# Attention's steps for 64 images: a loop over pairs of images written out

## The edit

The loop over pairs of images in `over_steps`, which all five engines' programs use, becomes a Python loop that runs while the program is built. The same two steps are then in the program 29 times, with `j` a plain number: the awaited values that came from the loop's register are constants, and so are image numbers, addresses in DRAM and the result of `isinstance(..., int)` tests. The order of work on each engine is the same. The loops over expert chunks stay.

```diff
             step(At(0, 0), True, True, False, False)
             step(At(0, 1), True, True, True, False)
             last = IMAGES // 2 - 1
-            with eng.Fori(1, last - 1) as j:
+            for j in range(1, last - 1):
                 for par in (0, 1):
                     step(At(j, par), True, True, True, True)
             step(At(last - 1, 0), True, True, True, True)
```

## What the kernel has to compute

```python
h = patchify(x, 16) @ W.T + b                         # (64, 196, 192)
# attention on _layernorm(h)
xn = layernorm(x, ln_w)
Q = xn[:, None] * W_qk[None, :, None, :]              # 12 heads, full width 192
attn = softmax(where(causal, Q @ Q.T / sqrt(192), -inf))
out = (attn @ (xn - mean(wte, axis=0))) / arange(1, S + 1)
h = h + out.reshape(B, S, 12 * 192) @ W_o.T
# experts on _layernorm(h)
probs = softmax(x @ gate_w.T); top_p, top_i = top_k(probs, 2)
buf[expert, place] = x                                # places beyond the capacity are dropped
z = rmsnorm(2 * buf) * norm_w
y = buf + (silu(z @ w1.T) * (z @ w3.T)) @ w2.T
h = h + sum over both experts of weight * y
```

## The kernel as it stood

| | |
|---|---|
| median of 3 runs | 3935.37 us (3930.55 to 3935.44) |
| profiled execution, its own time | 3948.49 us |
| its span in the trace | 3946.7 us |
| granted TensorE clock, mean | 0.967 |
| instructions | 114125 |
| TensorE matmul busy | 3531.4 us (89%) |
| VectorE busy | 2914.9 us (74%) |
| ScalarE busy | 2704.1 us (69%) |
| GpSimd busy | 2231.8 us (57%) |
| instruction queues | 5.19 MB and 1.48 MB in 498 packets |

### Profiler output for the unedited kernel

One profiled execution on the slowest core, in us unless ns is written; L12 is line 12 of the kernel. 1 busy time (PEld: TensorE's weight loads), 2 busy tenths in 40 slices (PEclk: granted clock), 3 DMA queues, 4 the chain that ended last, 5 costly groups with the idle time before them and its releaser, 6 DMA issues.

```text
span 3946.7 us, 114125 instructions
## 1 busy us (share of the span) xinstructions
PE 3531.4 (89%) x34976; PEld 2998.7 (76%) x34976; DVE 2914.9 (74%) x10920; ACT 2704.1 (69%) x8224; POOL 2231.8 (57%) x4063
## 2 busy tenths in 40 slices
PE   4489999999999999999999999999979999999994
PEld 2278888888888888888888888889846666666663
DVE  4469999988999999998899898989944444444431
ACT  1158888878888888887788888878735455455542
POOL 0036566665665656665566566656646666566664
PEclk8689999999999999999999999999989999999997
DMA  6682112112121111211212112111023333333334
GB/s 196 221 296 66 45 35 52 35 40 47 35 52 35 42 45 35 52 35 37 49 35 48 39 35 52 35 36 38 16 48 64 60 58 60 58 64 60 61 54 123
DMA packets 209004, 245.99 MB, mean 62 GB/s; under 512 B 37897, under 2 KB 188346, under 8 KB 204666
## 3 DMA queue, kind: packets, MB, share of 16 engines
q1 hardware_dynamic: 155258, 195.48, 17.9%
q0 software_dynamic: 53248, 43.84, 7.7%
HBM read 161.21 MB, written 87.61 MB: 63 GB/s over the span
## 4 chain that ended last, share of the span: by engine, by line
PE 35%; DVE 27%; issue 18%; POOL 11%; ACT 3%; DMA 2%; DVEq 1%; SPq 1%; POOLq 1%; ACTq 0%
POOL SUM L1375 7%; PE banks L650 7%; PE banks L606 5%; PE banks L588 4%; DVE PT L1018 4%; PE banks L542 4%; DVE L L1010 3%; DVE banks L996 3%; PE banks L745 3%; PE banks L614 3%; DVE L L1007 2%; PE banks L634 2%; PE banks L627 2%; DVE OT L1180 2%; DVE nm L996 1%
## 5 line engine op out<-in xcount | busy, mean ns | idle before, releaser
L1288 POOL TENSOR_SCALAR P<-P,rinv,nreg 98x98 f32<-98x98 f32 (+1 forms) x1536 | 806.0, 533 | 782.5 <-DVE rinv L1035 779.2
L1375 POOL DMA_INDIRECT SUM<-stream,desti x320 | 523.0, 1634 | 352.6 <-issue 337.8
L650 PE MATMUL banks<-wo,OT 128*98 128x192 f16 x6912 | 642.7, 248 | 20.3 <-DVE OT L1180 19.8
L852 ACT ACTIVATE P<-banks,nm 98x98 f32<-98x98 f32 (+1 forms) x1536 | 569.0, 376 | 132.7 <-DVE nm L996 129.1
L606 PE MATMUL banks<-XT,L 128*98 128x98 f16 (+1 forms) x7680 | 633.6, 230 | 1.9 <-DVE L L1010 1.9
L833 ACT ACTIVATE L<-xT,q 128x196 f16<-128x196 f32 x1536 | 617.7, 452 | 9.5
L650 PEld LDWEIGHTS banks<-wo,OT 128*98 128x98 f16 x6912 | 586.0, 125 | 40.4 <-DVE OT L1180 34.1
L542 PE MATMUL banks<-zT,w13t 128*128 128x490 f16 x2560 | 575.6, 372 | 19.3 <-DVE w2t L978 11.5
L588 PE MATMUL banks<-wtok,X 96*98 96x192 f32 x2048 | 546.9, 376 | 0.7 <-DVE hbuf L1079 0.7
L1200 DVE TENSOR_TENSOR raw<-banks,raw 128x490 f32<-128x490 f32 x256 | 171.2, 669 | 483.2 <-ACT raw L893 477.0
L606 PEld LDWEIGHTS banks<-XT,L 128*98 128x98 f16 x7680 | 520.0, 126 | 2.9 <-DVE L L1010 2.3
(11 more groups left out here) (194 smaller groups left out, 6576.0 us busy)
## 6 DMA issues: line engine op xcount, KB each, us to landing
X<-x SPq DMA_DIRECT2D x384, 189.0 KB, 3.9
stream<-L_attn_wte SPq DMA_DIRECT2D x28, 1344.0 KB, 8.2
BUF<-empty SPq DMA_DIRECT2D x64, 375.2 KB
rows<-BUF SPq DMA_DIRECT2D x64, 375.2 KB
SUM<-hout SPq DMA_DIRECT2D x64, 147.0 KB
out<-SUM SPq DMA_DIRECT2D x8, 1176.0 KB, 18.0
r<-L_ffn_w SPq DMA_DIRECT2D x64, 96.0 KB
SUM<-stream,desti POOLq DMA_INDIRECT x320, 3.4
```

The costliest lines, as they stand in the source:

```text
L650: mm = pe.matmul(o, OT[:, p, op, k, R * half:R * half + R], wo[:, wp, 3 * q + k, :], start=(q == 0 and half == 0 and k == 0 and (op, wp) = ...
L852: sc.activation(P[:, h % 4, cols], banks[0:R, h % 2, cols], ACT.Exp, bias=nm[:, h % 2, half:half + 1], scale=-1.0, accum_out=sums[:, h % 4 ...
L1288: po.tensor_scalar(P[:, h % 4, cols], P[:, h % 4, cols], rinv[:, h % 4, half:half + 1], nreg[:, half:half + 1], ALU.mult, ALU.mult).then_i ...
L1375: po.indirect_dma_start(SUM, bass.IndirectOffsetOnAxis(ap=desti[:, pc, m, :], axis=0), yout[:, pc, m, :], None, bounds_check=N + CHUNK - 1 ...
```

## On the chip

The edit saved 2.5% of the run time.

| | before | after |
|---|---|---|
| median | 3932.96 us (4 runs, 3929.01 to 3935.44) | 3835.84 us (4 runs, 3825.79 to 3839.33) |
| ratio | | 0.975, 95% interval 0.9729 to 0.9771 |
| profiled execution, its own time | 3948.49 us | 3825.79 us |
| its span | 3946.7 us | 3824.0 us |
| instructions | 114125 | 103758 |

A forecast was written before the change was run, and what follows sets the result against it. TensorE was taken to set the pace in attention; its gaps of 2.19 us times 29 gave 64 us, taken as 60 us off 3935 us: 3875 us, range 3853 to 3897 us.

The forecast's parts named there:

- The main cause: At TensorE's first transpose of every second image: the loop's jump costs an idle gap of about 2 us per pair.
- The step that failed first: Within an image: TensorE's waits of 0.2 to 0.5 us on GpSimd and VectorE stay as they are.
- The two marks 40.10 us apart: Consecutive images read as already written out, against 41.97 us across a gap; the difference taken as the jump's price.
- The check against "starving": Instruction fetch: the longer program asks for about the same 6.7 MB, as the written-out stretch shows no starving.
- The gap's 2.19 us: Before TensorE's first transpose, 400 to 2800 us: 59.2 us of waits in 27 gaps, 2.19 us each.
- the direct term: TensorE's gaps at the loop's end: 2.19 us times 29 iterations, 64 us saved, all on the path.
- The discount to 60 us: Some of the 64 us may return as waits on VectorE, which loses only some 1.1 us idle there.
- The slow case: Fetching 58 different images' instructions stalls TensorE 1.5 us per image: 87 us more, about 3962 us; slower had chance 0.04.

## Afterwards

### Why the prediction fell short

The forecast was 60 us, by TensorE's idle gaps at the loop's returns; the kernel gained 97 us (3932.96 to 3835.84 us). A mark below is a small matmul that occurs once in each image; the distance of two marks is the time of an image.

**The main cause was named rightly: TensorE's own return to the loop's start.** With TensorE's steps alone written out the kernel took 3878.95 us, 54 us less than before, with images otherwise as slow as before (39.80 us). With TensorE alone left in its loop it took 3994.07 us, 158 us more than with all written out. The gap is 1.9 to 2.5 us in the trace of before and stands at the first transpose of every second image. The other engines' returns matter little: GpSimd's nothing (3855.79 us with its loop kept, 3855.68 us with its steps written out and only its register work kept), all four together about half a microsecond each time. So 54 of the 97 us came with TensorE's loop, and the other 43 us with those of the other four engines.

At each return TensorE's instruction queue moves about 2.1 more packets of 16 KB (317 packets before, 258 with its steps written out, 287 with 13 returns in place of 28). The Trainium skill, page "Runtime: NRT & Kernel Launch", section "Instruction fetch mechanics", says that "Branching breaks sequential prefetch": a taken branch to code outside what is held makes the engine wait for a transfer. The packets agree with it, and so do their times in the trace of before: at each of the 28 returns one of these packets lands 0.04 to 0.71 us into the gap, and TensorE's first transpose starts 1.72 to 1.89 us behind that landing. Where the packet lands later, the gap is longer (correlation 0.96). What fills the 1.8 us behind the landing stays open.

**The step that failed first: the prediction held that within an image the change leaves TensorE's waits of 0.2 to 0.5 us on GpSimd and VectorE alone, and so its sum had nothing for the images themselves.** The image became faster between the returns as well, 39.79 us to 39.24 us, 32 us over 58 steps. The largest of the waits that were to stay, 0.45 us for GpSimd's copy of xn (the normalised tokens of the coming image), vanished. GpSimd comes to that copy late because of its own work ahead of it, above all a chain of seven tiny operations for the image before, each of which awaits the one ahead; with the loop's register a register instruction and one more wait stand between them, and the chain took 3.12 us instead of 2.73 us. VectorE had finished xn 3.5 us before the copy started. With everything written out but GpSimd's awaited values put through registers, images took 39.70 us: 0.46 of the 0.55 us came back. TensorE's own register arithmetic costs nothing (39.24 us with it). The shares do not add up: with GpSimd alone written out the wait for xn was gone too, yet images took 39.50 us. By elimination the 0.26 us that are missing there belong to the register work of VectorE, ScalarE or SyncE; no run tried these alone.

**Why it was missed: a stretch was taken for written-out code that was not.** The two marks 40.10 us apart at 329 and 369 us were read as an image outside the loop. They belong to the loop's first turn: the routing to which this matmul belongs starts two images late, and the first step that has it is the loop's first. So the comparison held the return apart but not the register work; what the constants are worth had no witness in it. Images that really are written out stand at the other end: the marks at 2721.88 and 2760.58 us are 38.70 us apart, and the same two are 38.70 us apart after the change. They are half a microsecond faster than the images after the change for a reason that stays open, so they too would have given only a hint. The check against "starving" in a longer program rested on the first two marks as well; its conclusion held all the same: no wait of TensorE on "issue" is left after the change, and the instruction queues moved less (5.97 MB against 6.67 MB).

**The third term was not in the sum: the clock.** Behind some gaps TensorE's granted clock fell to 0.50, its 1.2 GHz level, for several microseconds. In the trace of before five of 28 returns cost 1.7 to 6.3 us more for it, 22 us together. That execution was 15 us slower than the median, so the timed runs have less of it, by this some 7 us. 61 us of gaps, 32 us in the images and about 7 us of clock, the last an estimate, make 100 us, against 97 measured. Between the two traces, with 22 us of clock, they make 115 us; the loop's stretch is 116 us shorter there, of 123 us in all.

**The sizes.** The gap's 2.19 us was right; there are 28 returns for 29 turns, so the direct term is 61 us, not 64. The discount to 60 us for work given back on VectorE had a basis, as half a microsecond per return does appear where TensorE alone is written out and the other engines keep their loops; with those loops gone too there was nothing to give back.

**The slow case,** stalls of 1.5 us in each image for fetching a longer program, did not occur: images are 39.24 us apart through the stage and no wait on "issue" is left at TensorE from 400 to 2700 us.

### What to carry to other kernels

A loop's return can stop the engine that bounds the kernel for 2 us, and the price is per engine: find the gap that recurs once in each turn with "issue" as its releaser (in 5 of 27 cases here it was put down to GpSimd), and write out that engine's steps first. Then look at an engine that the bounding one awaits, and at all that it does ahead of the awaited operation: chains of tiny dependent operations there grow with each awaited value in a register, here by 0.07 us per link on GpSimd. Before using a stretch as the "without" case, count in the code which steps it belongs to.

Halving the returns is no half of the gain: with two pairs of images in each turn the kernel took 3918.26 us, 15 us less than before, where 32 us were expected. And speeding up the other engines around a remaining gap can make the kernel slower: GpSimd alone written out took 3970.64 us against 3938.57 us for before beside it, as the clock fell behind 14 of 28 gaps and not 5.

### What the runs showed of the hardware that was not expected

The same gap of TensorE has two prices. Behind gaps of 1.9 to 2.8 us the granted clock either stays at 1.00 or falls to 0.50, for about 3 to 14 us. Over all returns of a trace, gap and clock together, a return costs 3.0 us before (gaps 2.2), 4.4 us with two pairs in a turn (gaps 2.3), 4.65 us with GpSimd alone written out (gaps 2.3) and 5.95 us with TensorE alone in a loop (gaps 2.35). The gaps hardly differ; the number of falls does: 5 of 28, 11 of 13, 14 of 28 and 26 of 28. The falls are most frequent where the images between the gaps are fastest, 39.24 us with TensorE alone in the loop, but two pairs in a turn show them too with images of 39.8 us. What decides whether the clock falls is left open; no run varied it by itself.
